# The v projection of a graph attention layer, moved from the logits stage to the softmax stage

**Profile.** One profiled execution on the slowest core, in us unless ns is written; L12 is line 12 of the kernel. 1 busy time (PEld: TensorE's weight loads), 2 busy tenths in 40 slices (PEclk: granted clock), 3 DMA queues, 4 the chain that ended last, 5 costly groups with the idle time before them and its releaser, 6 DMA issues. The chain is left out here.

```text
span 2810.3 us, 43564 instructions
## 1 busy us (share of the span) xinstructions
PE 2308.6 (82%) x11621; PEld 1850.8 (66%) x11621; DVE 1753.9 (62%) x4916; ACT 1188.2 (42%) x2447; POOL 1330.0 (47%) x1004
## 2 busy tenths in 40 slices
PE   6798999947499999887999953994657777777998
PEld 4536888835377777776888843883435556566887
DVE  6615777635578888864555566773545555455877
ACT  2443444446255566441111111443546656563444
POOL 1543222044666776623212100336856666447886
PEclk9858999969699999998999985997979999998999
DMA  0102333199777787624222211437989999889998
GB/s 21 18 9 74 102 101 101 68 240 246 154 149 167 163 179 167 137 64 146 86 86 86 82 34 42 130 121 181 248 210 281 283 281 282 216 283 272 322 321 261
DMA packets 248739, 450.44 MB, mean 160 GB/s; under 512 B 40879, under 2 KB 43177, under 8 KB 248632
## 3 DMA queue, kind: packets, MB, share of 16 engines
q0 software_dynamic: 88240, 177.74, 32.8%
q1 hardware_dynamic: 160392, 271.47, 27.7%
HBM read 291.64 MB, written 157.45 MB: 160 GB/s over the span
## 5 line engine op out<-in xcount | busy, mean ns | idle before, releaser
L609 PE MATMUL e_ps<-e_m,e_same 128*128 128x256 f32 x320 | 103.0, 451 | 114.8 <-DVE e_carry L538 109.8
L686 POOL DMA_INDIRECT el_xs<-x,el_idx x40 | 39.9, 999 | 285.9 <-DVE el_idx L769 277.1
L755 ACT ACTIVATE el_xT_hi<-el_psT 128x512 fp32r<-128x512 f32 x80 | 43.4, 594 | 309.2 <-PE el_psT L730 309.2
L1183 POOL DMA_INDIRECT nm_u<-x_sums,nm_idx x79 | 123.9, 1568 | 103.5 <-issue 50.6
L934 POOL TENSOR_TENSOR ea_biased<-ea_sums,ea_bias_row 128x512 f32<-128x512 f32 x40 | 52.1, 1304 | 249.9 <-ACT ea_sums L1014 249.9
L1434 POOL DMA_INDIRECT n_x<-attended,n_idx x79 | 122.3, 1548 | 100.1 <-issue 39.1
L1171 POOL DMA_INDIRECT nm_x<-messages,nm_idx x79 | 129.0, 1633 | 82.5 <-DMA nm_x<-in_x_dram 65.1
L609 PEld LDWEIGHTS e_ps<-e_m,e_same 128*128 128x128 f32 x320 | 64.9, 218 | 146.7 <-DVE e_carry L538 123.4
L1928 POOL DMA_INDIRECT em_x<-in_x_dram,em_idx x40 | 40.6, 1014 | 237.3 <-DMA x_edges<-em_x 140.0
L1610 POOL DMA_INDIRECT n_v<-conv_sums,n_idx x79 | 123.6, 1564 | 47.6 <-DMA n_v<-conv_hidden 26.3
L614 PE MATMUL e_ps<-e_sums,e_carry 128*128 128x256 f32 x468 | 133.9, 412 | 13.3 <-ACT e_sums L577 13.2
(11 more groups left out here) (331 smaller groups left out, 7694.9 us busy)
## 6 DMA issues: line engine op xcount, KB each, us to landing
n_x<-x SPq DMA_DIRECT2D x156, 256.0 KB, 9.6
x_sums<-e_sums SPq DMA_DIRECT2D x80, 256.0 KB, 4.3
nm_x<-in_x_dram SPq DMA_DIRECT2D x78, 256.0 KB, 5.5
x<-nm_y SPq DMA_DIRECT2D x78, 256.0 KB, 6.9
x<-n_x SPq DMA_DIRECT2D x78, 256.0 KB, 10.8
conv_hidden<-n_gz SPq DMA_DIRECT2D x78, 256.0 KB, 11.3
n_v<-conv_hidden SPq DMA_DIRECT2D x78, 256.0 KB, 6.8
out_dram<-n_y SPq DMA_DIRECT2D x78, 256.0 KB, 6.7
```

Of the source, the lines that this page charges most:

```text
L609: last[c] = nc.tensor.matmul(ps[c][s % B][:, 0:HALF], same[s][:, :], part[:, half[c]], start=n == 0, stop=alone and part is parts[-1])
L1183: nc.gpsimd.indirect_dma_start(u[r][:, :], None, comp_b, bass.IndirectOffsetOnAxis(idx[:, 1, h, r:r + 1], 0), bounds_check=last_sum, compu ...
```

**Starting point.**

| what | value |
|---|---|
| median time (3 executions) | 2808.09 us (2807.91 to 2817.3) |
| span of the profiled execution | 2810.3 us |
| busy: PE, DVE, ACT, POOL | 2308.6, 1753.9, 1188.2, 1330.0 us |
| logits stage: first instruction, end of the last | 1264.94, 1656.37 us |
| its loop from 1360 to 1600 us: PE, DVE, ACT, POOL busy | 240.00, 128.34, 31.77, 51.86 of 240 us; PE clock 1.00 |
| softmax stage: first instruction, first of the attend stage | 1658.09, 1734.31 us |
| softmax from 1655 to 1720 us: PE, DVE, ACT, POOL busy | 0.29, 57.76, 7.93, 0.00 of 65 us; PE clock 0.53 |
| its 80 transposes, first | 1719.98 us |
| a GpSimd TENSOR_TENSOR of 128x512 float32 from the SBUF (ea_biased), a ScalarE ACTIVATE of 128x512 (el_xT_hi) | 1304, 594 ns |
| a gather of destination rows in the logits stage, from issue to landing | 3.5 us |

**Computes.**

```python
def _L2_gnn_ref(x, edge_index, att_bias, Wq, bq, Wk, bk, Wv, bv, Wo, bo):
    rows, cols = (edge_index[0], edge_index[1])
    q = (x @ Wq + bq).reshape(n, H, DK)
    k = (x @ Wk + bk).reshape(n, H, DK)
    v = (x @ Wv + bv).reshape(n, H, DK)
    logits = jnp.einsum('ehd,ehd->eh', q[rows] * scale, k[cols]) + att_bias
    row_max = jax.ops.segment_max(logits, rows, num_segments=n)
    p = jnp.exp(logits - row_max[rows])
    denom = jax.ops.segment_sum(p, rows, num_segments=n)
    att = p / denom[rows]
    y = jax.ops.segment_sum(att[:, :, None] * v[cols], rows, num_segments=n)
    out = y.reshape(n, H * DK) @ Wo + bo
```

**Change tried.** The logits stage loses the v projection: its matmuls, its bias, its stores and the start of Wv. It loads and splits Wv (once, at tile 4) for the next stage. The softmax stage gathers the destination rows again, transposes them again, and makes v beside the scans: GpSimd copies the index, issues the gather and subtracts for the lo part; ScalarE makes the hi part and a full copy, and empties the projection; TensorE transposes, multiplies (12 matmuls) and adds the bias with a 13th matmul. The exponential is issued by ScalarE after the copies of tile 12, and the 80 transposes of the softmax stand behind the last projection on TensorE.

```diff
-def edge_logits(nc, g, x, weights, biases, v_dram):
+def edge_logits(nc, g, x, weights, biases, then):
...
-        split = [split_weight(nc, ctx, n, w, KC, D) for n, w in zip(("wq", "wk", "wv"), weights)]
-        w_parts = Weights(nc, ctx, split)
-        (_, _, wq_hi, wq_lo), (_, _, wk_hi, wk_lo), (_, _, wv_hi, wv_lo) = split
+        split = [split_weight(nc, ctx, n, w, KC, D) for n, w in zip(("wq", "wk"), weights)]
+        w_parts, w_next = Weights(nc, ctx, split), Weights(nc, ctx, then)
+        (_, _, wq_hi, wq_lo), (_, _, wk_hi, wk_lo) = split
...
-                                                   (psk[h], 1, (wk_hi, wk_lo), k_done, k_out),
-                                                   (psv, 1, (wv_hi, wv_lo), v_done, v_out)):
+                                                   (psk[h], 1, (wk_hi, wk_lo), k_done, k_out)):
                     if isinstance(t, int) and t == 0:
-                        pe.wait_ge(w_parts.low, 3 if ps is psv else 1 + w)
-                    if ps is psv:
-                        if exists(back(i, s, 1)[0]):
-                            pe.wait_ge(out, t)
-                    elif exists(back(i, s, 2)[0]):
+                        pe.wait_ge(w_parts.low, 1 + w)
+                    if exists(back(i, s, 2)[0]):
                         pe.wait_ge(out, t - 1)
...
-                    act.wait_ge(v_done, t - 1)
+                    act.wait_ge(k_done, t - 1)
                 for w in range(2):
                     last = nc.scalar.activation(xT_hi[w][s % 2][:, :, :], psT[w][:, :, :], ACT.Copy)
                 last.then_inc(high, 1)
                 if exists(back(i, s, 3)[0]):
                     keep_logits(*back(i, s, 3))
+                if isinstance(t, int) and t == K:
+                    w_next.highs(act)
...
-                dve.wait_ge(v_done, t + 1)
-                if later(i):
-                    dve.wait_ge(stored[s], i * 16)
-                nc.vector.tensor_tensor(v[s][:, :], psv[:, :], bias[2][:, :], ALU.add).then_inc(v_out, 1)
...
                     finish(*back(i, s, 1))
+                if isinstance(t, int) and t == K:
+                    w_next.lows(dve)
...
+            w_next.load(sp)
...
+EXP_TILE = 12
+def edge_softmax(nc, g, x, split_v, bv, v_dram, then):
...
+            def store(i, s):
                 t = i * K + s
                 sp.wait_ge(v_out, t + 1)
-                sp.dma_start(v_dram[bass.ds(t * P, P), :], v[s][:, :]).then_inc(stored[s], 16)
-
...
+            skewed(sp, ET, [(0, store)], K)
+            for h in range(2):
+                sp.wait_ge(stored[h], ET // 2 * 16)
+
+        @block.gpsimd
+        def _(pool):
+            last_row = pool.to_reg(N - 1)
+
+            def stage(i, s):
+                t = i * K + s
+                if later(i):
+                    pool.wait_ge(got[s], i * 16)
+                nc.gpsimd.tensor_copy(idx[:, s:s + 1], g.dst_row[:, 0, bass.ds(t, 1)]).then_inc(ready, 1)
+
+            def gather(i, s):
+                t = i * K + s
+                if later(i):
+                    pool.wait_ge(x_turned, t - K + 1)
+                hold(pool, ready, t + 1, held)
+                nc.gpsimd.indirect_dma_start(xd[s][:, :], None, x, bass.IndirectOffsetOnAxis(idx[:, s:s + 1], 0),
+                                             bounds_check=last_row, oob_is_err=False).then_inc(got[s], 16)
+
+            def lows(i, s):
+                t, h = i * K + s, s % 2
+                pool.wait_ge(full, t + 1)
+                pool.wait_ge(high, t + 1)
+                if beyond(i, s, 2):
+                    pool.wait_ge(v_done, t - 1)
+                nc.gpsimd.tensor_tensor(xT_lo[h][:, :, :], xT[h][:, :, :], xT_hi[h][:, :, :].bitcast(F32), ALU.subtract)\
+                  .then_inc(low, 1)
+
+            skewed(pool, ET, [(-3, stage), (-2, gather), (0, lows)], K, ahead=3)
 
...
+            nc.vector.tensor_copy(ones[:, :], g.ones[:, :])
+            dve.wait_ge(bias_in, 16)
+            link(nc.vector.tensor_copy(bias_round[:, :], bias[:, :]))
+            link(nc.vector.tensor_tensor(bias[:, :], bias[:, :], bias_round[:, :].bitcast(F32), ALU.subtract))
+            link(nc.vector.tensor_scalar(bias[:, :], bias[:, :], g.ident[:, 1:2], None, ALU.mult))
+            nc.vector.scalar_tensor_tensor(bias_two[:, :], bias_round[:, :].bitcast(F32), g.ident[:, 0:1], bias[:, :],
+                                           ALU.mult, ALU.add).then_inc(bias_ready, 1)
 
...
-            link(nc.vector.tensor_tensor_scan(upto[:, :], gap[:, 0:EPAD], g.logits_T[:, :], -BIG, ALU.add, ALU.max))
-            link(nc.vector.tensor_tensor_scan(backwards(top), backwards(gap[:, 1:EPAD + 1]), backwards(upto),
+            link(nc.vector.tensor_tensor_scan(top[:, :], gap[:, 0:EPAD], logits[:, :], -BIG, ALU.add, ALU.max))
+            link(nc.vector.tensor_tensor_scan(backwards(top), backwards(gap[:, 1:EPAD + 1]), backwards(top),
                                               -BIG, ALU.add, ALU.max))
-            nc.vector.tensor_tensor(p[:, :], g.logits_T[:, :], top[:, :], ALU.subtract).then_inc(centred, 1)
+            nc.vector.tensor_tensor(logits[:, :], logits[:, :], top[:, :], ALU.subtract).then_inc(centred, 1)
+            weights.lows(dve)
             dve.wait_ge(expd, 1)
-            link(nc.vector.tensor_tensor_scan(upto[:, :], joined[:, 0:EPAD], p[:, :], 0.0, ALU.mult, ALU.add))
-
-            nc.vector.tensor_tensor_scan(backwards(top), backwards(gap[:, 1:EPAD + 1]), backwards(upto),
+            link(nc.vector.tensor_tensor_scan(top[:, :], joined[:, 0:EPAD], logits[:, :], 0.0, ALU.mult, ALU.add))
...
-            weights.lows(dve)
 
         @block.scalar
         def _(act):
-            weights.highs(act)
-            act.wait_ge(centred, 1)
-            nc.scalar.activation(p[:, :], p[:, :], ACT.Exp).then_inc(expd, 1)
+            def highs(i, s):
+                t, h = i * K + s, s % 2
+                act.wait_ge(x_turned, t + 1)
+                if beyond(i, s, 2):
+                    act.wait_ge(v_done, t - 1)
+                nc.scalar.activation(xT_hi[h][:, :, :], psT[h][:, :, :], ACT.Copy).then_inc(high, 1)
+                nc.scalar.activation(xT[h][:, :, :], psT[h][:, :, :], ACT.Copy).then_inc(full, 1)
+
+            def empty(i, s):
+                t, h = i * K + s, s % 2
+                act.wait_ge(v_done, t + 1)
+                if beyond(i, s, 2):
+                    act.wait_ge(stored[h], (i * 2 + s // 2) * 16)
+                nc.scalar.activation(v[h][:, :], psv[h][:, :], ACT.Copy).then_inc(v_out, 1)
+
+            def exponent(i, s):
+                if isinstance(i, int) and i * K + s == EXP_TILE:
+                    act.wait_ge(centred, 1)
+                    nc.scalar.activation(logits[:, :], logits[:, :], ACT.Exp).then_inc(expd, 1)
+                if isinstance(i, int) and i * K + s == 3:
+                    weights.highs(act)
+
+            skewed(act, ET, [(2, empty), (0, highs), (0, exponent)], K, peel=EXP_TILE // K + 1)
 
         @block.tensor
         def _(pe):
+            def turn(i, s):
+                t, h = i * K + s, s % 2
+                pe.wait_ge(got[s], i * 16 + 16)
+                if beyond(i, s, 2):
+                    pe.wait_ge(full, t - 1)
+                for c in range(KC):
+                    last = nc.tensor.transpose(psT[h][:, c, :], xd[s][:, c * P:(c + 1) * P], g.ident[:, :])
+                last.then_inc(x_turned, 1)
+
+            def project(i, s):
+                t, h = i * K + s, s % 2
+                pe.wait_ge(low, t + 1)
+                if beyond(i, s, 2):
+                    pe.wait_ge(v_out, t - 1)
+                elif t == 0:
+                    pe.wait_ge(bias_ready, 1)
+                for n, (a, b) in enumerate(((xT_hi, wv_hi), (xT_hi, wv_lo), (xT_lo, wv_hi))):
+                    for c in range(KC):
+                        nc.tensor.matmul(psv[h][:, :], a[h][:, c, :], b[:, c, :], start=n + c == 0, stop=False)
+                nc.tensor.matmul(psv[h][:, :], ones[:, :], bias_two[:, :], start=False, stop=True).then_inc(v_done, 1)
+
+            skewed(pe, ET, [(0, turn), (1, project)], K)
             pe.wait_ge(att_ready, 1)
...
+            split_v = [split_weight(nc, ctx, "wv", wv, KC, D)]
             with stage():
-                edge_logits(nc, g, x2, (wq, wk, wv), (bq, bk, bv), v)
+                edge_logits(nc, g, x2, (wq, wk), (bq, bk), split_v)
...
-                edge_softmax(nc, g, split)
+                edge_softmax(nc, g, x2, split_v, bv, v, split)
```

More of the change, by code:

```diff
@@ L660, in edge_logits @@
         q, k, prod = [sb(f"q{s}", [P, D]) for s in range(2)], [sb(f"k{s}", [P, D]) for s in range(2)], [sb(f"qk{s}", [P, D]) for s in range(2)]
-        v = [sb(f"v{s}", [P, D]) for s in range(K)]
-        bias = [sb(f"bias{n}", [P, D]) for n in range(3)]
+        bias = [sb(f"bias{n}", [P, D]) for n in range(2)]
         dots, logit = sb("dots", [P, K, HEADS]), sb("logit", [P, K, HEADS])
@@ L665, in edge_logits @@
```

(61 more changed lines are left out.)

**Effect.** The edit cost 1.2% of the run time.

The changed kernel takes 2850.06 us in the median (2841.06 to 2859.36, four executions) against 2811.89 us (2807.91 to 2817.3); the ratio of the two is 1.0124, with a 95% interval of 1.009 to 1.0158. It is slower, by 1.2%: little, but the interval keeps clear of 1.

A forecast was written before the change was run, and what follows sets the result against it. TensorE was taken to bound the logits stage, and GpSimd, shut out by VectorE's two-operand SBUF instructions, to lengthen the softmax stage: -112 + 140 = +28 us, so 2836 us, range 2780 to 2856 us.

The forecast's parts named there:

- What leaves the logits stage: Logits stage, TensorE never resting: v projection's 2.72 us a tile, 109 us, plus some 3 us at the start, -112 us.
- The projection alone: Softmax stage, v tiles with nothing in the way: TensorE needs 3.4 us a tile, 3.6 us with handoffs.
- The lock: Softmax stage: VectorE instructions with two SBUF operands block GpSimd, which gets about one instruction in between two of them.
- The timetable: Softmax stage: blocked until about 46 us, tile 12 at 86, scans end about 115, then 94 us and tail 8: 217 us.
- way to the other side: Softmax stage: a scan of 8 partitions leaves GpSimd alone, kernel about 2782 us; chance of faster 0.27.
- both terms: Logits stage -112 us and softmax stage about +140 us, summing to +28 us.

**Why the prediction was right.**

**The main cause.** The change moves the v projection to a stage where its GpSimd part is shut out for the whole length of VectorE's long instructions, so it gains next to nothing from running beside the scans. The logits stage gave back 113 us, the softmax stage grew by 137 us; in it GpSimd's instructions stood for 51.4 us beyond their usual lengths. With one operand of each scan taken from the PSUM in place of the SBUF (a zero, so that the scans ran without their segment masks), and all else as it was, the softmax stage fell from 213.0 to 175.0 us and the kernel came out at 0.9953 of the time before (0.992 to 0.9986). With the scans put strictly behind the projection, nothing stood, and the stage took only 13.6 us more than in the changed kernel, though the scans and what belongs to them last some 62 us.

**What leaves the logits stage.** The prediction took 2.72 us a tile off TensorE, 109 us, and 3 us at the start: 112 us. Measured 113.3 us: a tile went from 9.18 to 6.46 us, which makes 109 us, and the other 4.5 us came at the start of the stage. TensorE has no gap in that loop before the change (350.00 us busy of 350) and next to none after it (243.49 of 246), so nearly each microsecond taken from it counts.

**The projection alone.** The prediction took 3.6 us a tile with nothing in the way. Measured: between the two pairs of scans TensorE is busy without a gap, and with the scans put behind the projection a tile takes 3.5 us, 40 tiles some 140 us. The windows view of the changed kernel (length; busy time and instructions of PE, weight loads, DVE, ACT, POOL; then the granted TensorE clock, DMA share, GB/s), the stretch between the pairs and the second pair:

```profile
1600.00:1634.00 34.00, 34.00 (x166) 27.66 (x165) 0.00 (x0) 18.81 (x29) 22.75 (x28) 1.00 0.53 147
1634.00:1658.00 24.00, 7.06 (x22) 5.21 (x20) 22.51 (x2) 5.12 (x10) 21.70 (x3) 0.67 0.09 33
```

TensorE drops from 34.00 of 34 us to 7.06 of 24 us while the two scans run, and GpSimd, "busy" for 21.70 us, finishes no more than a subtraction and a copy of one column in that time. TensorE's granted clock is not what made the stage long: it was 1.00 between the pairs and 0.97 from 1658 to 1746 us, and there the tiles come 3.5 us apart.

**The lock.** The step that decided was read from one row of the kernel before: a gather by GpSimd that took 3.09 us in place of 1.00 beside a VectorE instruction of 2.29 us with two SBUF operands. The prediction carried it over to the scans, with one GpSimd instruction in between. It held: 11.49, 11.03, 10.40 and 10.71 us beside the four scans, the last for a copy of one column that takes 0.18 us alone. It is not bandwidth, since so small a copy stood for a whole scan. And it is the place of the operand, not the scan: with a zero in the PSUM as one operand, scans of the same 10.81 us left GpSimd at 1.03, 1.28 and 0.18 us. That the zero was one element read again and again does not matter: in an earlier stage of the kernel before, a gather beside a subtraction with a whole operand in the PSUM took its usual 1.55 us, and 1.90 us beside the same subtraction with both operands in the SBUF. The Trainium skill, page "SBUF — State Buffer", section "Who interferes with whom", has the rule that a Vector instruction with two SBUF inputs contends with a GpSimd one that reads the SBUF and that the later one blocks fully; the 10.71 us agree, and the runs extend it to scans over 8 partitions.

**The timetable.** The prediction had one or two tiles done at 46 us, tile 12 at 86 us, the scans ended at about 115 us with some 26 tiles left, and a stage of 217 us. Measured from 1547 us: the subtraction of the logits ends at 45 us with two tiles past GpSimd, the exponential behind tile 12 starts at 83 us, the scans end at 110 us with 26 tiles left for GpSimd, the last projection ends at 204 us, the stage at 213 us. The steps came out one by one, so the total is not a matter of luck.

**What of the gain would have been there.** The prediction's way to the other side, a projection that runs freely beside the scans, was put at 2782 us, 26 us below the kernel before. With one operand of the scans in the PSUM the stage is still 175 us, against the 162 us put for it, since the compare, the mask, the subtraction and the split of Wo went on to shut GpSimd out: its instructions there stood for some 11 us. So even free of the scans (and, in that run, without their masks) the change is worth about half a per cent. The reason, worked out and not tested by a run, is what it adds: with a second transpose and a 13th matmul a tile costs 3.5 us, against 2.72 us saved, and the stage's start and tail come on top.

**The exponential.** Its place behind tile 12 makes VectorE wait 35 us but sets nothing: with the exponential issued behind tile 3, the third and the fourth scan came some 31 us earlier in the stage, and the stage took 213.0 us again.

**The size.** Forecast was +28 us; the profiles show +23.5 us in the two stages and +9 us in stages that the change leaves alone, and the medians +38 us. The 9 us are within what unchanged stages differ by between executions. The size is no finer than that: the executions of the changed kernel spread over 18 us, and sixteen further executions of the kernel before, taken beside the later runs, went from 2806.3 to 2843.7 us with a median of 2824.3 us. So the sum in the two stages, +23.5 us, is the better test of the forecast's +28 us; there both terms came out within 4 us of what was forecast (-113.3 for -112, +136.8 for +140).

**What to carry to other kernels.**

An engine that idles beside a long VectorE instruction is free only if its work needs nothing that the instruction holds: before moving work to GpSimd, look for one row where a GpSimd instruction overlaps a VectorE instruction with two SBUF operands, and compare its length with the usual one. Where the two must run together, try one operand of VectorE's in the PSUM: that left GpSimd free here. Otherwise count on one instruction of GpSimd between two of VectorE's that wait for one another, whatever their lengths, and on less where VectorE goes on without a pause. Count a moved piece at its price in the new place: here 3.5 us a tile against the 2.72 us that it cost where it was.

**What the runs showed of the hardware.**

- The exclusion holds in both directions for GpSimd's subtractions: behind one of them VectorE's subtraction took 6.37 us in the changed kernel and 5.48 us when nothing ran beside it, the fourth scan 11.70 and 10.81 us, the split of Wo 3.83 and 2.27 us. A gather does not hold VectorE in this way: the second scan of the changed kernel started at 1574.82 us, while a gather was on GpSimd until 1575.63 us, and took its usual 10.81 us.
- An instruction with a single SBUF operand can hold GpSimd too: beside the mask (a TENSOR_SCALAR of 8x5121 float32, 2.82 us alone, about 0.55 ns an element where the compare takes 1.07) a copy of one column took 2.77 us in place of 0.18, also in the run where the scans no longer held it.
- A few partitions are enough: the scans use 8 of 128, and GpSimd's subtractions on all 128 stood for as long as the scan lasted.
- The two engines do not always take turns. In the run with the scans' operand in the PSUM, one subtraction of GpSimd's stood for 8.14 us, through VectorE's subtraction (5.48 us) and the split of Wo (2.27 us), which started without a pause behind it. In the run with the exponential behind tile 3, the third scan followed the split of Wo as closely, and yet a subtraction of GpSimd's that had started beside the split got in between: it took 2.01 us, and the scan 11.88 us in place of 10.81 (timelines of VectorE and of GpSimd):

```profile
1602.98 2.29 DVE L434 TENSOR_TENSOR wo_lo<-full_wo,wo_hi 128x2048 fp32r<-128x2048 f32 x1 [9.09 <-ACT wo_hi L428]
1605.19 11.88 DVE L936 TENSOR_TENSOR_SCAN es_top<-es_joined,logits_T 8x5120 f32<-8x5120 f32 x1
...
1604.38 2.01 POOL L903 TENSOR_TENSOR es_xT_lo<-es_xT,es_xT_hi 128x512 fp32r<-128x512 f32 x1 [3.99 <-ACT es_xT L952]
```

The other way round, in the kernel before, a subtraction of VectorE's that takes 0.69 us stood for 5.73 us, through four additions of GpSimd's that follow one another:

```profile
791.27 5.45 POOL L1177 TENSOR_TENSOR nm_x<-nm_x,nm_b_row 128x512 f32<-128x512 f32 x4
791.56 5.73 DVE L1331 TENSOR_TENSOR nm_hT_lo<-nm_hT,nm_hT_hi 128x512 fp32r<-128x512 f32 x1 [0.67 <-ACT nm_hT_hi L1249]
```

What decides who goes next was not tested.
